# The causal mask as a TensorE product, and one maximum per bank on VectorE, in an attention and expert kernel

**Trace summary.** How to read it: one execution, slowest core, us unless ns; L and a number is a source line. 1 busy time by engine, 2 the same in 40 slices (tenths; PEclk the granted TensorE clock), 3 DMA queues, 4 the chain that set the end, 5 groups by cost and what they waited for, 6 DMA issues and landing times.

```text
span 350.1 us, 7208 instructions
## 1 busy us (share of the span) xinstructions
PE 281.2 (80%) x2052; PEld 165.0 (47%) x2053; DVE 240.9 (69%) x955; ACT 192.4 (55%) x416; POOL 159.3 (46%) x250
## 2 busy tenths in 40 slices
PE   7789998798987867998775999577547999999800
PEld 7334432234242422243321343377537998999800
DVE  2684488497999876789987856637924766767505
ACT  4501255378776655567745678233424867888700
POOL 6910044233544338834367145722673534465630
PEclk9975558699999989699997899959685999999985
DMA  4530115421362213540121006232233686665036
GB/s 150 180 94 0 46 46 161 101 75 48 97 194 79 75 39 100 187 119 15 35 72 39 1 3 182 67 110 82 70 111 103 175 255 173 176 195 165 30 126 249
DMA packets 36549, 36.96 MB, mean 106 GB/s; under 512 B 6388, under 2 KB 28950, under 8 KB 36512
## 3 DMA queue, kind: packets, MB, share of 16 engines
q1 hardware_dynamic: 34240, 32.28, 30.9%
q0 software_dynamic: 2272, 4.24, 3.6%
HBM read 24.27 MB, written 12.56 MB: 105 GB/s over the span
## 4 chain that ended last, share of the span: by engine, by line
PE 52%; DVE 19%; issue 11%; ACT 5%; another core or an unknown queue 4%; DMA 3%; POOL 3%; SPq 1%; ACTq 1%; DVEq 1%; POOLq 0%
PE banks L709 8%; PE banks L603 8%; PE banks L566 7%; DVE scratch L953 7%; PE banks L720 6%; PE banks L728 5%; PE banks L589 4%; DMA p_t<-y_rows 2%; PE banks L624 2%; PE banks L613 2%; PE banks L656 2%; PE banks L630 2%; PE banks L635 1%; PE banks L650 1%
## 5 line engine op out<-in xcount | busy, mean ns | idle before, releaser
L953 DVE CUSTOM_DVE_ANT_0 scratch<-banks,causal 128x128 bf16<-128x128 f32 (+3 forms) x256 | 115.2, 486 | 28.3 <-PE banks L566 24.4
L799 ACT ACTIVATE p_t<-banks 128x512 f32<-128x512 f32 (+1 forms) x192 | 94.9, 532 | 48.6 <-PE banks L589 46.2
L566 PE MATMUL banks<-k_stack,q_stack 48*128 48x128 bf16 (+3 forms) x256 | 67.5, 335 | 11.4 <-DVE row_max L953 8.9
L1333 POOL TENSOR_SCALAR_AFFINE_SELECT p_t<-p_t 128x512 f32<-128x512 f32 x64 | 40.0, 640 | 72.6 <-ACT p_t L799 72.4
L589 PE MATMUL banks<-q_stack,k_stack 50*128 50x128 bf16 (+3 forms) x256 | 64.9, 324 | 2.1 <-DMA q_stack<-neg_max 2.0
L709 PE MATMUL banks<-xt_s,w_s 128*128 128x128 f32 x312 | 46.9, 298 | 12.4 <-ACT xt_s L831 11.9
L603 PE MATMUL banks<-p_t,v_ones 128*32 128x128 f32 (+3 forms) x512 | 52.2, 486 | 0.0
L566 PEld LDWEIGHTS banks<-k_stack,q_stack 48*128 48x128 bf16 x256 | 18.3, 96 | 69.1 <-DVE row_max L953 36.3
L1172 DVE TENSOR_TENSOR h_s<-banks,b_s 128x512 f32<-128x512 f32 x39 | 27.0, 691 | 34.4 <-PE banks L709 20.8
L709 PEld LDWEIGHTS banks<-xt_s,w_s 128*128 128x128 f32 x312 | 42.4, 210 | 15.3 <-ACT xt_s L831 14.9
L720 PE MATMUL banks<-w_s,a_s 128*128 x312 | 43.2, 284 | 0.9 <-ACT y_s L851 0.7
(11 more groups left out here) (161 smaller groups left out, 333.4 us busy)
## 6 DMA issues: line engine op xcount, KB each, us to landing
w_s<-W SPq DMA_DIRECT2D x47, 256.0 KB
q_stack<-q_planes SPq DMA_DIRECT2D x30, 96.0 KB, 2.3
k_stack<-k_planes SPq DMA_DIRECT2D x30, 96.0 KB, 2.4
x_s<-x_rows SPq DMA_DIRECT2D x39, 65.0 KB, 2.4
p_t<-y_rows SPq DMA_DIRECT2D x4, 512.0 KB, 5.4
q_planes<-parts SPq DMA_DIRECT2D x4, 384.0 KB, 2.5
k_planes<-parts SPq DMA_DIRECT2D x4, 384.0 KB
q_planes<-parts SPq DMA_DIRECT2D x4, 256.0 KB, 3.2
```

The costliest lines, as they stand in the source:

```text
L566: last = nc.tensor.matmul(ps_scores[:, unit % RING, 2 * P * at:2 * P * at + width], q_stack[rows, n % GROUPS, place(r), t * P:(t + 1) * P] ...
L799: nc.scalar.activation(p_t[:, n % 2, at:at + size], ps_shifted[:, unit % RING, 0:size], ACT.Exp, scale=SCALE).then_inc(exp_done, 1)
L953: nc.vector.tensor_tensor_reduce(out=scratch[:, count % 4, 0:width], in0=ps_scores[:, unit % RING, 2 * P * at:2 * P * at + width], in1=cau ...
L1333: nc.gpsimd.affine_select(out=diag, in_=diag, compare_op=ALU.is_ge, fill=0.0, base=0, pattern=[[0, R], [1, P]], channel_multiplier=-1)\
```

**Timings so far.**

| | before |
|---|---|
| median of 3 runs | 358.06 us (356.36 to 358.92) |
| profiled execution: its own time | 351.86 us |
| its span | 350.1 us |
| mean granted TensorE clock in it | 0.862 |
| busy, share of the span: TensorE matmul | 281.2 us (80%) |
| VectorE | 240.9 us (69%) |
| ScalarE | 192.4 us (55%) |
| GpSimd | 159.3 us (46%) |

**Task.**

```python
def attention(x, qw, kw, vw, ow):            # x (4, 512, 128), 16 heads of 8
    Q, K, V = split_heads(x @ qw), split_heads(x @ kw), split_heads(x @ vw)
    score = jnp.einsum('bhqd,bhkd->bhqk', Q, K) / jnp.sqrt(128.0)
    score = score - 1e10 * (1.0 - jnp.tril(jnp.ones((512, 512))))
    weights = jax.nn.softmax(score, axis=-1)
    return merge_heads(jnp.einsum('bhqk,bhkd->bhqd', weights, V)) @ ow

def experts(x, W1, b1, W2, b2, Wg, bg):      # 8 experts, 128 -> 512 -> 128, two per token
    top, idx = jax.lax.top_k(x @ Wg + bg, 2)
    comb = (one_hot(idx, 8) * jax.nn.softmax(top)[..., None]).sum(axis=-2)
    h = jnp.einsum('td,edf->etf', x, W1) + b1[:, None, :]
    a = jnp.where(even_expert, gelu(h), silu(h))
    y = jnp.einsum('etf,efd->etd', a, W2) + b2[:, None, :]
    return jnp.einsum('te,etd->td', comb, y)

x = x + attention(layernorm(x), ...)
x = x + experts(layernorm(x), ...)
```

**Patch.** A scores unit is now one bank: one head for the tiles of 512 and 384 keys, two heads for those of 256 and 128, so 12 units in a step. After the shifted unit of the slot TensorE adds the mask to the bank's diagonal blocks, as a product of a bfloat16 identity with a bfloat16 mask of 128 x 128 that accumulates onto the scores. VectorE takes one plain maximum over the bank. The shifted products read all 64 rows of their half of the stacks, with the spare rows cleared first. The idle transposes are placed anew (one before each scores unit of steps 0 to 2, four at the first units), the stacks of step 4 and later are loaded from slot 6 and not slot 0, the loads of b2 are spread over four steps, and two stages of each batch (x_transpose, v_project) stand in other slots.

```diff
-SCORES = [(r, tiles) for r in range(R) for tiles in ((0, 1), (2,), (3,))]
+SCORES = [(3, (0,)), (2, (0,)), (1, (0, 2)), (3, (1,)), (2, (1,)), (1, (1, 3)),
+          (3, (2,)), (2, (2,)), (0, (0, 2)), (3, (3,)), (2, (3,)), (0, (1, 3))]
 NSC = len(SCORES)
-SCORES_BEFORE = [sum(len(tiles) for _, tiles in SCORES[:i]) for i in range(NSC + 1)]
-NMAX = SCORES_BEFORE[NSC]
 FIRST_AHEAD = 2
+LOAD_AT = NSC // 2
+FILL = lambda n: int(n < 3)
+FIRST_FILL = 4
...
+        if valid(n + 2):
+            events.append(("mask", n + 2, slot))
...
-    ("ln1_normalise", -7, 2, 2), ("ln1_normalise", -7, 3, 3), ("x_transpose", -5, 9), ("q_project", -4, 7),
-    ("k_project", -4, 9), ("v_project", -1, 3), ("attn_transpose", 5, 7), ("project", 5, 9),
+    ("ln1_normalise", -7, 2, 2), ("ln1_normalise", -7, 3, 3), ("x_transpose", -6, 11), ("q_project", -4, 7),
+    ("k_project", -4, 9), ("v_project", -1, 11), ("attn_transpose", 5, 7), ("project", 5, 9),
...
-        causal = sb("causal", [P, SEQ])
+        causal = sb("causal", [P, P], BF16)
...
-                if (stage, i) == ("scores", 0) and n + 1 < STEPS:
+                if (stage, i) == ("scores", 0 if n + 1 < GROUPS else LOAD_AT) and n + 1 < STEPS:
                     load_stacks(n + 1)
-                    if n == 3:
+                    if n == 2:
                         sp.dma_start(b1_s[:, :, :], b1.rearrange("e p f -> p e f")).then_inc(experts_loaded, 16)
-                        sp.wait_ge(b2_cleared, 1)
-                        for t in range(TILES):
-                            sp.dma_start(b2_s[t * EXPERTS:(t + 1) * EXPERTS, t * P:(t + 1) * P],
-                                         b2.rearrange("e d a -> e (d a)")).then_inc(b2_loaded, 16)
+                    if 4 <= n < 4 + TILES:
+                        t = n - 4
+                        if t == 0:
+                            sp.wait_ge(b2_cleared, 1)
+                        sp.dma_start(b2_s[t * EXPERTS:(t + 1) * EXPERTS, t * P:(t + 1) * P],
+                                     b2.rearrange("e d a -> e (d a)")).then_inc(b2_loaded, 16)
                     if 4 <= n < 4 + EXPERTS:
...
                 if stage == "scores":
-                    r, tiles = SCORES[i]
-                    unit = NSC * n + i
+                    t, heads = SCORES[i]
+                    unit, width = NSC * n + i, P * (t + 1)
                     if n and i == 0:
                         pe.wait_ge(stack_loaded[n % 2], 16 * 4 * ((n + 1) // 2))
                     if not n:
-                        pe.wait_ge(first_ready[0], place(r) + 1)
-                        pe.wait_ge(first_ready[1], place(r) + 1)
+                        pe.wait_ge(first_ready[0], place(heads[-1]) + 1)
+                        pe.wait_ge(first_ready[1], place(heads[-1]) + 1)
                     if unit >= RING:
-                        pe.wait_ge(max_done, maxima(unit - RING + 1))
-                    for at, t in enumerate(tiles):
-                        width, rows = P * (t + 1), rows_of(r, SCORE_ROWS)
-                        last = nc.tensor.matmul(ps_scores[:, unit % RING, 2 * P * at:2 * P * at + width],
-                                                q_stack[rows, n % GROUPS, place(r), t * P:(t + 1) * P],
-                                                k_stack[rows, n % GROUPS, place(r), 0:width], start=True, stop=True,
-                                                skip_group_check=True)
-                    last.then_inc(scores_ready, 1)
+                        pe.wait_ge(max_done, unit - RING + 1)
+                    fill(FIRST_FILL if n == 0 and 0 < i < 4 else FILL(n), ps_scores[:, unit % RING])
+                    for at, r in enumerate(heads):
+                        rows = rows_of(r, SCORE_ROWS)
+                        nc.tensor.matmul(ps_scores[:, unit % RING, at * width:(at + 1) * width],
+                                         q_stack[rows, n % GROUPS, place(r), t * P:(t + 1) * P],
+                                         k_stack[rows, n % GROUPS, place(r), 0:width], start=True, stop=False,
+                                         skip_group_check=True)
+                elif stage == "mask":
+                    t, heads = SCORES[i]
+                    unit, width = NSC * n + i, P * (t + 1)
+                    if unit == 0:
+                        pe.wait_ge(causal_ready, 1)
+                        pe.wait_ge(ident_ready, 2)
+                    nc.tensor.matmul(ps_scores[:, unit % RING, 0:len(heads) * width]
+                                     .rearrange("p (h k) -> p h k", k=width)[:, :, width - P:width],
+                                     ident_half[:, :], causal[:, :].unsqueeze(1).to_broadcast([P, len(heads), P]),
+                                     start=False, stop=True, skip_group_check=True).then_inc(scores_ready, 1)
...
-                        rows = rows_of(r, SCORE_ROWS + MAX_PARTS)
+                        rows = rows_of(r, HALF)
...
-                        for part in range(2):
-                            pe.wait_ge(part_ready[part], 2)
-                            for at in range(R):
-                                picked(at, part)
-                        pe.wait_ge(part_ready[2], 2)
-                    for side in range(2):
-                        picked(2 * i + side, 2).then_inc(first_filled, 1)
+                        for part in range(3):
+                            for side in range(2):
+                                pe.wait_ge(part_ready[part], side + 1)
+                                for at in range(side, R, 2):
+                                    last = picked(at, part)
+                                    if part == 2:
+                                        last.then_inc(first_filled, 1)
+                        fill(FIRST_FILL, ps_scores[:, 0])
...
-            def warm(times, bank):
+            def fill(times, bank):
 
                 for _ in range(times):
                     nc.tensor.transpose(bank[:, 0:P], ident[:, :], ident[:, :])
...
             for event in MAIN:
+                stage, n, i = event
                 attention(*event)
-                stage, n, i = event
                 if stage in ("x_transpose", "k_project") and n == 0:
-                    warm(WARM_ON if stage == "x_transpose" else WARM_ON // 2, ps_scores[:, RING - 1])
-                if stage == "scores" and (n == 0 and i >= NSC // 2 or n == 1):
-                    warm(2, ps_pv)
...
+            nc.vector.memset(q_stack[:, 1:].rearrange("p g i t -> p (g i t)").bitcast(F32), 0.0).then_inc(stacks_cleared, 1)
...
                 elif stage == "scores":
-                    r, tiles = SCORES[i]
-                    unit = NSC * n + i
-                    if i == 0:
-                        dve.wait_ge(causal_ready, 1)
-                        if n >= 2:
-                            dve.wait_ge(max_split, MAX_PARTS * (n - 1))
+                    t, heads = SCORES[i]
+                    unit, width = NSC * n + i, P * (t + 1)
+                    if i == 0 and n >= 2:
+                        dve.wait_ge(max_split, MAX_PARTS * (n - 1))
                     dve.wait_ge(scores_ready, unit + 1)
-                    for at, t in enumerate(tiles):
-                        count = maxima(unit) + at
-                        if count >= 4:
-                            dve.wait_ge(max_done, count - 3)
-                        width = P * (t + 1)
-                        col = PT_ORDER[r] * TILES + t
-                        nc.vector.tensor_tensor_reduce(
-                            out=scratch[:, count % 4, 0:width],
-                            in0=ps_scores[:, unit % RING, 2 * P * at:2 * P * at + width],
-                            in1=causal[:, SEQ - width:SEQ], scale=1.0, scalar=MASKED, op0=ALU.add, op1=ALU.max,
-                            accum_out=row_max[:, n % 2, col:col + 1]).then_inc(max_done, 1)
+                    at = PT_ORDER[heads[0]]
+                    nc.vector.tensor_reduce(
+                        row_max[:, n % 2].rearrange("p (h t) -> p h t", t=TILES)[:, at:at + len(heads), t],
+                        ps_scores[:, unit % RING, 0:len(heads) * width].rearrange("p (h k) -> p h k", k=width),
+                        AX_X, ALU.max).then_inc(max_done, 1)
```

More of the change, by code:

```diff
@@ L268, in build @@
         neg_max = sb("neg_max", [MAX_PARTS * R * TILES, 2, P], BF16)
-        scratch = sb("scratch", [P, 4, SEQ], BF16)
         p_t = sb("p_t", [P, 2, PT_SIZE])
@@ L350, in build @@
         ident_ready, causal_ready, ones_ready = sem("ident_ready"), sem("causal_ready"), sem("ones_ready")
-        v_cleared = sem("v_cleared")
+        stacks_cleared, v_cleared = sem("stacks_cleared"), sem("v_cleared")
         dve_chain, pool_chain = sem("dve_chain"), sem("pool_chain")
@@ L385, in build @@
         drained = filled
-        maxima = lambda units: NMAX * (units // NSC) + SCORES_BEFORE[units % NSC]
         x_tiles = x.rearrange("b (p t) d -> p b t d", p=P)
@@ L435, in load_stacks @@
```

(22 more changed lines are left out.)

**Estimate beforehand.** It took VectorE's maxima to set the pace from about 60 to 220 us, TensorE close behind, and TensorE at a 0.57 clock to bound 25 to 60 us. 358 - 10 + 3 - 8 = 343 us, range 326 to 361.

**Effect.** The kernel now needs 2.1% less time.

| | before | after |
|---|---|---|
| median | 359.12 us (350.55 to 365.17, 10 runs) | 347.28 us (342.54 to 352.71, 10 runs) |
| profiled execution: its own time, its span | 351.86, 350.1 us | 346.08, 344.3 us |
| mean granted TensorE clock in it | 0.862 | 0.938 |
| TensorE matmul busy | 281.2 us | 291.6 us (85%) |
| VectorE busy | 240.9 us | 236.0 us (69%) |

The ratio of the times is 0.9788 with a 95% interval of 0.9687 to 0.9889: 1.1 to 3.1% faster, 2.1% at the middle. It compares only the runs within 1.5% of each kernel's quickest, and so differs from the ratio of the two medians (0.967), which are those of all runs.

What follows compares the result with a forecast made beforehand.

Steps and rivals of the forecast that it cites:

- The first term: Attention steps, about 60 to 220 us: plain maxima save about 23 us of VectorE, of which 10 us counted.
- The charge for the products: TensorE gains 192 mask products, an estimated 35 us at most, partly in idle time; 3 us charged beyond what was withheld.
- The strongest case against: Maxima also wait for ScalarE's exponential, products cost TensorE about 1 us a step, clock stays low early: 370 us.
- The clock term: 25 to 60 us: new idle transposes may hold the clock up; up to 15 us to win, 8 counted.

**Why the prediction was right in direction and wrong in size.**

The kernel got faster by 2.1% (1.1 to 3.1; 3.3% by the medians of all runs), not by the 4.2% (343 from 358 us) that was forecast; the time itself, 347.28 us, lies within the range of 326 to 361. The direction was right, but mostly by another cause than the first one named. That the sum came within 4.3 us of the time is luck in part: the clock gave more than was counted, and the products cost more.

**The main cause is TensorE's granted clock, and the mask products, with the idle transposes, are what holds it up.** Without the products, all else as changed, the kernel took 356.8 us at a mean clock of 0.858, against 347.3 at 0.928 with them: taking away 192 matmuls that show 47.6 us of busy time made it about 9.6 us slower (7 us between the quickest executions, at clocks of 0.881 and 0.935), and TensorE's busy total stayed where it was, at 291.0 us against 291.6. From 20 to 60 us its clock was 0.55 and then 0.51, where the changed kernel had 1.00. With the products kept but VectorE's old masked maxima put back it took 349.7 us at 0.929, so beside the products VectorE's new instruction is worth some 2 us, within the scatter. Without the products it is less even: with the masked maxima and the old scores units put back as well, the kernel took 363.9 us (361.3 to 364.9) at 0.840, 7 us more than the 356.8 with plain maxima over one-bank units. No run tells the maxima and the units apart there.

**The first term, 10 us from VectorE, failed.** The prediction held that VectorE's maxima set the pace, added the accumulator reads (21.3 us) to the masked maxima (115.2 us) and got a saving of some 23 us. In the timeline each read starts inside the maximum before it, and mostly together with the next instruction, so it cost next to no time. VectorE's whole busy time fell by 4.9 us (a clearing of the query stacks at the start is new in it), and by 1.0 us in the five steps from the second to the seventh save of pv (45.33 to 44.31); that save is ScalarE's copy of a step's pv out of PSUM. Of the four stretches of 40 us from 60 to 220 us, VectorE was the fullest engine only in the two that were quoted, 100 to 140 and 140 to 180 us; from 60 to 100 and from 180 to 220 us TensorE was busy for 34.3 and 33.7 of 40 us and VectorE for 31.7 and 27.7. The estimate for the plain maximum itself was good: 110.4 us against 114. Perfetto Trace Analysis in the Trainium skill (Optimizing Scalar/DVE Operations) says that the write-acknowledgement half of an instruction's overhead overlaps with the next instruction; the trace agrees that instructions overlap, with 0.22 us from start to start of a masked maximum that shows as 0.29, and does not show which part of it does.

**The charge for the products, 3 us, was too small.** At full clock on both sides they, with the units that came with them, lengthened five steps from 50.5 to 55.2 us in the kernel before: 0.9 us a step, an estimated 15 us over 16 steps. The charge rested on an estimate of 35 us at most for loads and products (192 x 2 x 96 ns is 36.9); the products alone show as 47.6 us, 248 ns each. The strongest case against had the products on TensorE's path at about 1 us a step, and had that right; but it had the clock stay low early, and there the clock rose and outweighed them.

**The clock term, 8 us for the new idle transposes, had the right place and the wrong agent.** The stretch from 25 to 60 us did go from 0.57 to 1.00, and the first save of pv came 9.6 us earlier. But the new idle transposes alone in the kernel before gave 359.0 us and no gain, and in the changed kernel with the mask back on VectorE they did not hold the clock beyond 28 us. Products and idle transposes together held it in the early steps; without the idle transposes the changed kernel took 353.5 us, and its clock fell at 20 us and came back at about 36. The prediction had filed the products under cost alone.

The sizes fit an estimate: a line through the 34 executions of the kernel before that ran beside the experiments (clocks of 0.794 to 0.871) gives 3.1 us for 0.01 of mean clock. The median clock rose by 0.092, worth some 29 us by that slope, which is carried beyond the clocks it was taken from; the products give back some 15, and the medians differ by 11.8. The rest of some 2 us is within the scatter. The later loading of the stacks, on the chain that ended last with 2% of the span, may be a part of it (3 us quicker with the old loads, within overlapping ranges).

The Trainium skill, TensorE: Matmul & The Clock Gate (What's actually happening), describes a gate that passes half or all of the pulses according to how busy TensorE has been. The two levels, 0.50 and 1.00 of 2.4 GHz, are those seen here. But busy in the profile's row does not tell the two apart here: in the changed kernel with the mask back on VectorE the clock fell at 28 us behind 5.00 busy us of 5, and with the products it stayed up behind the same 5.00. Perfetto Trace Analysis in the Trainium skill (Identifying the Most-Contended Engine) warns that matmul busy time is no good measure of how close TensorE is to its roofline; here the same 20.00 busy us, from 20 to 40 us, held 64 matmuls at a mean clock of 0.55 without the products and 122 at 1.00 with them.

Not settled: the products with the plain maxima, alone in the kernel before, made it slower (379.2 us, clock 0.824), and with the idle transposes beside them it scattered from 346.2 to 369.6 us; in the slowest of these executions the clock still fell in later steps. Going back to 50-row products or to the old loads, one at a time, did not bring that about (347.9 and 344.2 us). The moved stages and the new order of the first stack, and these parts together, were not tried.

**What to carry to other kernels.**

Where TensorE's clock changes between stretches, an added or a removed matmul is priced by what it does to the clock as well as by its own time; read the granted clock by stretch before moving work on or off TensorE, and test by removing the added work. Before counting an instruction's listed time as a saving, look in the timeline whether it overlaps its neighbours: a group's busy time is additive only where it does not. Where a kernel's executions scatter, list time against mean clock first; here the two went together (correlation -0.95 over 34 executions of the kernel before).

**What the runs showed of the hardware.**

- With the mask back on VectorE the clock fell from 1.00 to 0.50 at 28 us although TensorE showed no idle time in the 5 us before; it was mostly alternating idle transposes with scores products over 48 rows. With a 128-row mask product between them it stayed at 1.00. With mask and scores products but no idle transposes it fell at 20 us and was back at about 36.
- Leaving out 192 small products, 47.6 us of busy time, made the kernel slower by about 9.6 us (medians of 10 and 12 executions).
- The same idle transposes were worth nothing in the kernel before (359.0 us) and about 6 us beside the products (353.5 to 347.3, within overlapping ranges).
- Two masked maxima in a row with their accumulator reads start 0.22 us apart at 128 columns, though the maximum shows 0.29 and the read 0.09.
